# Early-fusion block: another staging of the work ahead of the convolution (128-partition text transfers, a spectrum in two partition halves)

### What is the reference?

```python
h = patches(x) @ W.T + b + pos_emb             # 16 image tokens of 144
h = concatenate([h, txt], axis=1)              # 128 text tokens
# S4 layer, sequence length L = 64 (axis 0), 256 channels, 16 states a channel
u = layernorm(h)
v = [B, P] outer [C, conj(P)]                  # four complex products per state
r = sum_n v / (z - w_n) * dt                   # Cauchy sums, 33 frequencies
k_f = r00 - r01 * r10 / (1 + r11)
k = irfft(k_f)                                 # 64 lags a channel
h = h + silu(causal_conv(u, k) + u * D)
# then h = h + ffn(layernorm(h)), routed tokens through attention and MLP
```

### What was edited?

Every part is ahead of the convolution, except the output stores.

- The text loads and the output stores: one transfer over 128 partitions for each chunk, instead of two over 64 partitions. The weights and the image are asked for ahead of all text, and chunk 1 after chunk 5.
- TensorE embeds image positions 0 and 1 first, then sums the Cauchy products, then goes on with positions 2 to 7. The Cauchy products of the upper half of the channel groups go to partitions 64 to 96 of two PSUM banks, so that the spectrum is 97 x 128 elements an operation, not 33 x 256. `dft` is loaded to both halves.
- Half of the right-hand sides (`rhsB`) is written by ScalarE instead of GpSimd, and GpSimd's state products are taken two at a time (12 steps instead of 24). One square of VectorE moves to ScalarE.
- The moments come in another order (two chunks ahead of the spectrum instead of three), the embedded rows are copied to `h0` before chunk 0's turn, and each reciprocal of a deviation (`normaliser`) comes one step later. ScalarE evicts early Toeplitz batches ahead of its rows of a set instead of after them, and the rows are shared out anew.

The diff, cut to its core:

```diff
 RW_ACT = 15
-SETS = ((1, 2, 3), (4, 5), (0,), (6, 7), (8,))
-ACT_ROWS = {0: (8, 24), 1: (32, 40), 3: (48, 56), 4: (64, 67)}
-POOL_ROWS = {0: (24, 32), 1: (40, 48), 2: (0, 8), 3: (56, 64), 4: (67, 69)}
-DVE_ROWS = (69, 72)
-TOEP_AFTER = {1: range(0, 1), 2: range(1, 5), 3: range(5, 8)}
+FQ = 64 + FR
+HH = HF // 2
+SETS = ((2, 3), (4, 5), (0, 1), (6, 7), (8,))
+ACT_ROWS = {0: (16, 24), 1: (32, 38), 2: (0, 6), 3: (48, 56)}
+POOL_ROWS = {0: (24, 32), 1: (38, 48), 2: (6, 16), 3: (56, 64)}
+DVE_ROWS = (64, 72)
+TOEP_BEFORE = {1: range(0, 2), 2: range(2, 4), 3: range(4, 7), 4: range(7, 8)}
...
         t1 = wf[:, 26368:26368 + NE].rearrange("p (f m) -> p f m", m=FR)
-        qs = late[0:FR, 0:2048].rearrange("p (f c e) -> p c f e", f=HF, c=8)
-        gt = late[0:FR, 2048:4096].rearrange("p (c f e) -> p c f e", c=8, f=HF)
+        er2 = wf[:, 0:NE].rearrange("p (f m) -> p f m", m=FR)
+        ta, tb = (wf[:, 1088 + 64 * i:1152 + 64 * i].rearrange("p (x f) -> p x f", x=2) for i in range(2))
+        qs = late[0:FQ, 0:1024].rearrange("p (f c e) -> p c f e", f=HH, c=8)
+        gt = late[0:FQ, 2048:3072].rearrange("p (c f e) -> p c f e", c=8, f=HH)
         kk = s4in[0:S].rearrange("p a b -> p (a b)")[:, 0:D]
 
...
+        def halves(x):
+
+            return x.rearrange("s (g n) d -> g s n d", g=2)
 
...
-            for dst, name in ((dft[:, :], "dft"), (drow[:, :], "drow"), (ident[:, :], "ident"), (cst, "cst"),
+            for lo, hi in ((0, FR), (FR, 64), (64, FQ)):
+                sp.dma_start(dft[lo:hi, :], a["dft"][0:hi - lo, :]).then_inc(s["const"], 16)
...
-                for g in range(2):
-                    lo = (c - 1) * CH + 64 * g
-                    sp.dma_start(h0[64 * g:64 * g + 64, pos_of(c), :], a["txt"][:, lo:lo + CH, :]).then_inc(s_txt[c], 16)
-
-            for c in (1, 2, 3):
-                text(c)
+                sp.dma_start(h0[:, pos_of(c), :], halves(a["txt"])[:, :, (c - 1) * CH:c * CH, :]).then_inc(s_txt[c], 16)
+
             sp.dma_start(wT, a["wT"]).then_inc(s["img"], 16)
             sp.dma_start(img, a["img"]).then_inc(s["img"], 16)
+            for c in (2, 3):
+                text(c)
             for g in range(2):
                 sp.dma_start(posb[64 * g:64 * g + 64, :, :],
                              a["pos_emb"][g * 8:g * 8 + 8, :].rearrange("(o n) d -> o n d", o=1).to_broadcast([64, 8, D])
                              ).then_inc(s["pos"], 16)
             sp.dma_start(brow, a["b"].rearrange("(o d) -> o d", o=1).to_broadcast([P, D])).then_inc(s["pos"], 16)
-            for c in range(4, NCH):
+            for c in (4, 5, 1, 6, 7, 8):
                 text(c)
...
-                for g in range(2):
-                    lo = 8 * g if c == 0 else 16 + 64 * g + (c - 1) * CH
-                    sp.dma_start(out[:, lo:lo + CH, :], h0[64 * g:64 * g + 64, pos_of(c), :]
-                                 ).then_inc(s["outd01" if c < 2 else "outd"], 16)
+                rows = halves(out[:, 0:16, :]) if c == 0 else halves(out[:, 16:TOK, :])[:, :, (c - 1) * CH:c * CH, :]
+                sp.dma_start(rows, h0[:, pos_of(c), :]).then_inc(s["outd01" if c < 2 else "outd"], 16)
...
-            pe.wait_ge(s["x"], 1)
-            pe.wait_ge(s["rhs"], 1)
-            for f in range(HF):
-                o = psum[0:FR, 4 + f // 8, (f % 8) * 64:(f % 8) * 64 + 64]
-                mm(o, er[:, f, :], rhsA[:, f].rearrange("p c e -> p (c e)"), start=True, stop=False)
-                ins = mm(o, ei[:, f, :], rhsB[:, f].rearrange("p c e -> p (c e)"), start=False, stop=True)
-            ins.then_inc(s["q"], 1)
-
             def embed(j):
                 for k in range(KC):
...
-            for j in range(6):
+            for j in range(2):
                 embed(j)
 
-            pe.wait_ge(s["const"], 144)
+            pe.wait_ge(s["x"], 1)
+            pe.wait_ge(s["rhs"], 2)
+            for f in range(HH):
+                for part, stat, mov in ((0, er, rhsA), (1, ei, rhsB)):
+                    for g in range(2):
+                        o = psum[64 * g:64 * g + FR, 6 + f // 8, f % 8 * 64:f % 8 * 64 + 64]
+                        ins = mm(o, stat[:, f + HH * g, :], mov[:, f + HH * g].rearrange("p c e -> p (c e)"),
+                                 start=(part == 0), stop=(part == 1))
+            ins.then_inc(s["q"], 1)
+
+            for j in range(2, 6):
+                embed(j)
+
+            pe.wait_ge(s["const"], 176)
             pe.wait_ge(s["g"], 1)
-            mm(psum[0:S, 2, 0:D], dft[:, 0:S], gt[:, 0].rearrange("p f e -> p (f e)"), start=True, stop=False)
-            mm(psum[0:S, 2, 0:D], dft[:, S:2 * S], gt[:, 2].rearrange("p f e -> p (f e)"), start=False, stop=False)
-            mm(psum[0:S, 2, 0:D], drow[:, D:D + S], drow[:, 0:D], start=False, stop=True).then_inc(s["k"], 1)
+            for g in range(2):
+                rows, chs = slice(64 * g, 64 * g + FR), slice(g * D // 2, (g + 1) * D // 2)
+                o = psum[0:S, 2 + 3 * g, 0:D // 2]
+                mm(o, dft[rows, 0:S], gt[rows, 0].rearrange("p f e -> p (f e)"), start=True, stop=False)
+                mm(o, dft[rows, S:2 * S], gt[rows, 2].rearrange("p f e -> p (f e)"), start=False, stop=False)
+                ins = mm(o, drow[:, D:D + S], drow[:, chs], start=False, stop=True)
+            ins.then_inc(s["k"], 1)
 
             for j in range(6, CH):
                 embed(j)
 
             pe.wait_ge(s["kk"], 1)
             pe.wait_ge(s["shift"], 1)
-            pe.wait_ge(s["embv"], CH // 2)
 
             def build(u, t, o):
...
             pe.wait_ge(s["kk"], 1)
             pe.wait_ge(s["shift"], 1)
-            pe.wait_ge(s["embv"], CH // 2)
...
                     pe.wait_ge(s["toep"], m - 3)
+                elif k < 3:
+                    pe.wait_ge(s["embv"], 2 + k)
                 for i in range(16):
...
             fn(s4v[:, 1, :], s4in[:, 1, :], ACT.Exp).then_inc(s["act_s4"], 1)
+            fn(not_own, c_e, ACT.Copy, scale=-1.0).then_inc(s["er2"], 1)
+            act.wait_ge(s["er"], 1)
+            fn(er2, er, ACT.Square).then_inc(s["er2"], 1)
+
+            act.wait_ge(s["er2"], 1)
+            act.wait_ge(s["vres"], 1)
+            for e in range(HG):
+                fn(rhsB[:, :, 0:4, e].rearrange("p f c -> p c f"), s4v[:, 8:12, :], ACT.Identity, scale=c_e[:, e:e + 1])
+                ins = fn(rhsB[:, :, 4:8, e].rearrange("p f c -> p c f"), s4v[:, 4:8, :], ACT.Identity,
+                         scale=not_own[:, e:e + 1])
+            ins.then_inc(s["rhs"], 1)
 
             def deviations(n):
...
 
             for n in range(len(SETS)):
                 deviations(n)
+                for m in TOEP_BEFORE.get(n, ()):
+                    act.wait_ge(s["built"], m + 1)
...
-            TT(er, col1(aw, FR), cb, ALU.mult)
+            TT(er, col1(aw, FR), cb, ALU.mult).then_inc(s["er"], 1)
             link(TT(t1, col1(bw, FR), cb, ALU.mult))
             link(TT(ei, sb_, t1, ALU.subtract))
-            TT(iv, ei, ei, ALU.mult)
-            link(TT(t1, er, er, ALU.mult))
-            link(TT(iv, iv, t1, ALU.add))
+            link(TT(iv, ei, ei, ALU.mult))
+            v.wait_ge(s["er2"], 2)
+            link(TT(iv, iv, er2, ALU.add))
             link(v.reciprocal(iv, iv))
             TT(er, er, iv, ALU.mult)
             TT(ei, ei, iv, ALU.mult).then_inc(s["x"], 1)
...
-                link(v.tensor_copy(late[0:FR, 0:2048], psum[0:FR, 4:8, :].rearrange("p b x -> p (b x)")))
-                v.wait_ge(s["const"], 144)
+                link(v.tensor_copy(late[0:FQ, 0:1024], psum[0:FQ, 6:8, :].rearrange("p b x -> p (b x)")))
+                normaliser(0)
+                v.wait_ge(s["const"], 176)
                 q = [qs[:, i] for i in range(8)]
...
 
                 v.wait_ge(s["k"], 1)
-                v.wait_ge(s["rhs"], 1)
-                v.tensor_copy(kk, psum[0:S, 2, 0:D]).then_inc(s["kk"], 1)
-                v.wait_ge(s["const"], 144)
+                v.wait_ge(s["rhs"], 2)
+                for g in range(2):
+                    ins = v.tensor_copy(kk[:, g * D // 2:(g + 1) * D // 2], psum[0:S, 2 + 3 * g, 0:D // 2])
+                ins.then_inc(s["kk"], 1)
+                v.wait_ge(s["const"], 176)
                 v.tensor_copy(shift[:, :], pick).then_inc(s["shift"], 1)
...
+            def place(lo, hi):
+
+                v.wait_ge(s["posadd"], 1)
+                for i in range(lo, hi):
+                    v.wait_ge(s["emb"], i + 1)
+                    TT(h0[:, 2 * i:2 * i + 2, :].rearrange("p j d -> p (j d)"), psum[:, i if i < 2 else 1 + i, :],
+                       posb[:, 2 * i:2 * i + 2, :].rearrange("p j d -> p (j d)"), ALU.add).then_inc(s["embv"], 1)
...
-                normaliser(n)
-
-            for c in SETS[0]:
-                ins = row_statistics(c)
-            link(ins)
+
+            row_statistics(2)
+            link(row_statistics(3))
             set_moments(0)
             kernel_spectrum()
             row_statistics(4)
+            kernel_parts()
```

(63 more changed lines are left out.)

### What does the profiler show before the change?

One profiled execution on the slowest core, in us unless ns is written; L12 is line 12 of the kernel. 1 busy time (PEld: TensorE's weight loads), 2 busy tenths in 40 slices (PEclk: granted clock), 3 DMA queues, 4 the chain that ended last, 5 costly groups with the idle time before them and its releaser, 6 DMA issues.

```text
span 469.5 us, 10964 instructions
## 1 busy us (share of the span) xinstructions
PE 337.7 (72%) x4598; PEld 290.4 (62%) x4598; DVE 301.6 (64%) x782; ACT 195.8 (42%) x462; POOL 143.7 (31%) x156
## 2 busy tenths in 40 slices
PE   0049989799999990003695796558899879989890
PEld 0049779799999980002584555446668657867670
DVE  6966993415223339999897866986836990872502
ACT  2033043744443335776945362153460672251410
POOL 6947252400000009998174193000000300110303
PEclk9999985579999996555967997877999999989996
DMA  4999910000006929911899301100000000000000
GB/s 111 225 377 223 229 29 1 3 1 3 3 3 147 212 50 244 211 40 29 226 350 376 122 2 51 43 1 1 1 1 2 25 1 4 6 19 3 27 0 24
DMA packets 28111, 40.25 MB, mean 86 GB/s; under 512 B 2748, under 2 KB 24478, under 8 KB 25630
## 3 DMA queue, kind: packets, MB, share of 16 engines
q1 hardware_dynamic: 26526, 36.33, 29.0%
q0 software_dynamic: 1536, 3.22, 1.9%
HBM read 19.55 MB, written 20.97 MB: 86 GB/s over the span
## 4 chain that ended last, share of the span: by engine, by line
PE 51%; DVE 26%; POOL 8%; issue 7%; ACT 5%; DMA 2%; SPq 0%; DVEq 0%; POOLq 0%; ACTq 0%
PE psum L448 14%; PE psum L423 9%; PE psum L627 7%; PE psum L616 5%; DVE st L1020 5%; PE psum L398 3%; PE psum L597 3%; POOL work L1396 2%; DMA work<-h_rows,small 2%; PE psum L582 2%; DVE work L1186 2%; PE psum L569 1%; ACT h L781 1%; DVE work L1184 1%; DVE work L1188 1%
## 5 line engine op out<-in xcount | busy, mean ns | idle before, releaser
L448 PE MATMUL psum<-work 64*64 64x72 f32 x1024 | 69.7, 302 | 3.4 <-ACT work L688 3.4
L448 PEld LDWEIGHTS psum<-work 64*64 64x64 f32 x1024 | 65.7, 187 | 3.6 <-issue 3.6
L1418 POOL DMA_INDIRECT out_rows<-work,small x16 | 15.8, 985 | 163.8 <-DVE work L1284 161.1
L1374 POOL TENSOR_TENSOR work<-h,rwb 128x1024 f32<-128x1024 f32 x15 | 34.8, 2361 | 82.8 <-DVE h L1012 82.8
L1012 DVE TENSOR_TENSOR h<-h,work 128x576 f32<-128x576 f32 x32 | 24.3, 758 | 54.7 <-ACT work L697 54.6
L423 PE MATMUL psum<-s4in,shift 64*64 64x64 f32 x1024 | 48.9, 265 | 2.1 <-DVE h L975 2.1
L423 PEld LDWEIGHTS psum<-s4in,shift 64*64 64x64 f32 x1024 | 46.5, 177 | 2.5 <-issue 2.5
L697 ACT ACTIVATE work<-psum 128x576 f32<-128x576 f32 x32 | 20.8, 651 | 44.7 <-PE psum L448 44.7
L616 PE MATMUL psum<-h 128*128 128x272 f32 x128 | 33.1, 414 | 6.4 <-ACT h L744 6.4
L616 PEld LDWEIGHTS psum<-h 128*128 128x128 f32 x128 | 24.7, 197 | 13.9 <-ACT h L744 8.5
L744 ACT ACTIVATE work<-psum 128x256 f32<-128x256 f32 (+1 forms) x40 | 15.2, 384 | 42.5 <-PE psum L554 29.1
(11 more groups left out here) (249 smaller groups left out, 772.9 us busy)
## 6 DMA issues: line engine op xcount, KB each, us to landing
out_rows<-h SPq DMA_DIRECT2D x18, 512.0 KB, 6.6
h<-in_txt SPq DMA_DIRECT2D x16, 512.0 KB, 30.5
h_rows<-h SPq DMA_DIRECT2D x4, 2048.0 KB, 14.3
work<-in_img SPq DMA_DIRECT2D x1, 3072.0 KB, 22.1
work<-in_pos_emb SPq DMA_DIRECT2D x2, 512.0 KB, 24.7
h_rows<-h SPq DMA_DIRECT2D x4, 256.0 KB, 9.0
h<-in_w SPq DMA_DIRECT2D x1, 1024.0 KB, 4.9
work<-in_w SPq DMA_DIRECT2D x1, 1024.0 KB, 5.5
```

What stands on the lines that cost most here:

```text
L448: ins = mm(psum[h, GB * (n % CSLOT) + i // BCH, i % BCH:BCH * POS:BCH], toep[h, toep_of(ch), :, ch % TCH], xn[h, :, ch], start=True, stop= ...
L1374: pool.tensor_tensor(rw_products[:, p, :], h0[:, p, :], row1(rwb[:, :], RW_TILE), ALU.mult).then_inc(s["rwprod"], 1)
```

### What were the times without the change?

| what | value |
|---|---|
| measured time, median of 3 runs | 472.21 us (471.39 to 472.57) |
| the profiled execution's own time | 471.52 us |
| its span in the profile | 469.5 us |
| mean granted TensorE clock | 0.865 of full speed |
| busy: TensorE / VectorE / ScalarE / GpSimd | 72% / 64% / 42% / 31% |
| first Cauchy product on TensorE | at 29.64 us |
| first embedding product | at 39.48 us |
| lags `kk` copied | at 59.72 us |
| first Toeplitz product | at 64.35 us |
| first convolution product | at 94.12 us |
| last addition behind the convolution | ends at about 176.5 us |

### Did it help?

The kernel now needs 43.3% more time.

The changed kernel takes 676.66 us (median of 4 runs, 673.3 to 677.25) against 471.82 us for the kernel before (471.39 to 472.57). The ratio is 1.4334, with a 95% interval of 1.4275 to 1.4393. The prediction was 462.3 us, faster; the change made the kernel 43% slower.

A forecast was written before the change was run, and what follows sets the result against it. One chain ahead of the convolution was taken to set the time: spectrum about 9 us earlier, Toeplitz products 12 us earlier, part given back to VectorE, so convolution 10 us earlier, at about 84 us. Forecast 462.3 us, range 457.5 to 468.5 us.

The forecast's parts named there:

- the loads of the text: Ahead of the convolution: given no time of their own; only the image's landing, at about 21 us, was timed.
- the forecast 84 us: Convolution start, about 10 us earlier than 94.12 us, after VectorE's moments, copies and last eight rows.
- the output stores hardly count: Output stores: TensorE does not wait for them, though the gathers next to them may move by a microsecond.
- The rival that was named: Ahead of the convolution: late image, Cauchy sums held behind half-speed embeddings, later VectorE moments; 475 us, slower given 0.05.
- The copy and the spectrum: VectorE ahead of the lags: some 10 us on 97 partitions instead of 14.8 us on 33, ready at 45 us.
- The first Toeplitz product: TensorE ahead of the convolution: lags at 48 us, products start at 52 us, 12 us earlier.
- A chunk of moments: VectorE behind the spectrum: seven chunks instead of six, each 8 x 0.41 = 3.3 us.
- The duration of the Toeplitz products: TensorE ahead of the convolution: products run from 52 us and end at 78 us; 26.39 us before.
- VectorE's and ScalarE's rows set the start: Convolution start: VectorE busy until about 82 to 85 us; last normaliser waits for ScalarE behind batch 6's eviction.
- The prediction let all of it come through: From convolution start to the end: TensorE is busy until the last addition, so an earlier start should come through.

### Why was the prediction wrong?

**The main cause.** The merged transfers walk the two token halves as their slowest dimension, and so each runs on 2 of the 16 DMA engines: a DMA share of 0.13 and 53 GB/s for 144 us, with two packets under way for 92% of the time, where the kernel before had 1.01 and 272 GB/s while it loaded, with 16 or more under way. The change took the time from about 472 to 676.66 us. With the two transfers put back, and all else of the change kept, it was 463.79 us. With the nesting alone turned round (sequences outside, halves inside), still one transfer of 1 MB over 128 partitions, it was 459.41 us (for the same work on rows in another order, as in the next two). Transfers of 512 KB over 64 partitions, as before, gave 679.0 us when their slowest dimension was made 2, and 519.0 us at 106 to 112 GB/s when it was made 4. Neither the size of a transfer, nor its partitions, nor the new order of the work on the engines is the cause.

The Trainium skill, "DMA: Bandwidth & Descriptors", section "Why a DMA increments its semaphore by 16 and not by 1", says that the number of engines is the largest k up to 16 that divides the slowest non-unit dimension of both access patterns, and its section "Rules for kernel authors" warns that an outermost dimension below 16 confines a transfer to at most that many. The runs here agree: 2 gives a share of 0.13, 4 gives digits of 2 on the page (0.26 in the stretch from 30 to 95 us), and 64 gives 0.94. Which engines they were the traces do not show.

**The step that failed: the transfers were not priced.** The prediction let the text arrive by the time VectorE wanted it: apart from the image's landing its sum is engine work alone, and the loads of the text stand in it at nothing, without a reason. The line of the diff that decides it is `s (g n) d -> g s n d`. By the rate measured afterwards, eight text loads of 1 MB (1.05 MB each in units of a million bytes) at 53 GB/s are 8 x 1.05 / 0.053 = 158 us, on a stage of 94 us. VectorE stood idle for 122.4 us ahead of the moments, and the convolution began at 195.28 us instead of the forecast 84 us. The prediction also said that the output stores hardly count because TensorE does not wait for them. That was so before, at 341 GB/s, where no engine's wait in the trace is put down to a store. At 53 GB/s the last landed only by 509.7 us, and TensorE, VectorE and ScalarE each stood still for 96 to 102 us, since the keys of the attention go where the output was being read from. With the loads alone put back the kernel took 564.57 us, 100.8 us more than with both back; that is what the stores cost.

**The rival that was named was the wrong one.** The strongest way to a slower kernel was said to be a late image, at 475 us. The image was early: 11.2 us from issue to landing against 22.1 us, asked for ahead of the text, and the first embedding began at 19.76 us, where the prediction had the image there at about 21 us.

**The mechanism on the engines was right, and several of its sizes were off.** With the transfers back the convolution started at 82.44 us, against 94.12 us before and about 84 us in the prediction, and the kernel took 463.79 us against a forecast of 462.3 us, a ratio of 0.9816 (0.9729 to 0.9903) to the one before. But the terms inside that sum were not all right:

- The copy and the spectrum were put at some 10 us and took 13.7 us (32.64 to 46.36 us), against 14.8 us before. One operation of 97 x 128 elements took 4.62 us of it, where the others took 0.2 to 1.3 us; GpSimd's product of 128 x 2048 elements ran beside it for 4.55 us. In the kernel with the sequences outermost that product began before the copy and held up one small operation for 2.1 us only, and the same work took 11.4 us.
- The first Toeplitz product was put at 52 us, 4 us behind the lags, and came at 56.88 us: the last two embeddings took 7.11 us between the two.
- A chunk of moments was put at 8 x 0.41 = 3.3 us and took 2.71 us from first start to last end.
- The duration of the Toeplitz products was put at 26 us, as before, and was 15.19 us. The granted clock (third number from the right) goes with it:

```profile
64.35:90.74 26.39, 26.37 (x512) 26.19 (x512) 13.83 (x51) 13.02 (x21) 10.49 (x20) 0.53 0.01 3
```

```profile
56.88:72.07 15.19, 15.19 (x513) 15.05 (x512) 14.70 (x49) 10.47 (x19) 9.64 (x18) 1.00 0.31 70
```

The first line is the kernel before, near the lower level of 1.2 GHz; the second is the one with the transfers back, at the full 2.4 GHz. Before, the clock had been full from 40 to 64 us, with TensorE busy for 22.2 of these 24 us. With the transfers back TensorE had been idle for 4.1 us ahead of the lags, and the clock was lowered earlier, on the lags and the last embeddings (0.61 from 44.9 to 51.7 us), and full again on the products. Why it fell where it did was not isolated.

So TensorE had finished its products at 72 us, and VectorE's and ScalarE's rows set the start, as the prediction had said. Its slack there hid the two late steps. That 463.79 us lies so near the forecast is in part luck: the start came 11.7 us earlier instead of 10 us, and less of it reached the end.

**Not all of the earlier start reaches the end.** The prediction let all of it come through. With the transfers back the moments behind the convolution began 11.7 us earlier than before (164.85 against 176.56 us), and the time fell by 8.6 us (472.4 to 463.79 us). In the profiled execution, which took 466.26 us and so is the slowest of its four, the span was only 5.3 us shorter. In it the granted clock was 0.79 from 250 to 300 us, where the 50 us that answer to it had 0.86 before. That this is where the rest went was not tested.

### What carries over to other kernels?

When a diff re-nests a transfer, read the slowest dimension of both sides before anything else, and multiply it by the rate of one engine (about 27 GB/s here, for counts of 2 and 4) for a bound. The merged transfer with two halves outside moved 53 GB/s where the pair it replaced had moved 272 GB/s in loads and 341 GB/s in stores. With the 64 sequences outermost the same 1 MB moved at 362 GB/s. In a profile the sign is a flat plateau of GB/s at a low DMA share (0.13 with 2, 0.26 with 4) while an engine waits for the data. And an output store "off the path" still owns its tile until it has landed: ask who writes there next.

### What did the runs show of the hardware that was not expected?

All engines busy is not one rate. Pairs over 64 partitions loaded text at 257 GB/s with a DMA share of 1.02 (10 to 60 us, transfers put back), and single transfers over 128 partitions at 362 GB/s with a share of 0.94. The packet records show the difference: a packet of 8 KB took 591 ns in the median in the first and 311 ns in the second, with 16 or 17 under way in both. On two or four engines it took 309 ns, whether over 64 partitions or over 128. So it takes both, 64 partitions and all the engines at once, to make the load slow; why was not tested. Stores showed nothing of this: pairs reached 342 GB/s at 309 ns.

The convolution started at 76.51 us with the single transfers and at 82.44 us with the pairs. Only part of these 5.9 us is shown to be the text: VectorE waited 6.3 us for it in the pairs, 1.3 us in the single transfers, and copied the Cauchy sums 2.2 us later.

Small VectorE operations next to GpSimd's products of 128 x 1024 elements (2.4 us each, one behind the other) took turns oddly. Before, five operations on 128 x 72 elements took 2.0, 2.4, 2.4, 2.3 and 2.3 us, about one product each. After, the first took 11.24 us and the other four under 0.3 us each. The sum was 11.3 us before and 12.2 us after, and both times the slow ones ended within 0.2 us of the last product (at 211.4 us before and 312.4 us after). What decides between the two was not tested. The last two lines are those of the changed kernel's timeline of VectorE:

```profile
301.35 11.24 DVE L900 TENSOR_TENSOR vec<-st 128x72 f32<-128x72 f32 x1
312.51 0.27 DVE L901 TENSOR_TENSOR vec<-st 128x72 f32<-128x72 f32 x1
```
